# Window attention with a feed-forward layer: the sums of the value products move from SBUF to free columns of their PSUM bank

### What does this kernel compute?

```python
# 8x8 queries per window, 12x12 keys, 6 heads of 16, 1024 windows a picture, 2 pictures
qs = qs * SCALE
attn = jnp.einsum('bqd,bkd->bqk', qs, ks)
attn = attn + rel_pos_emb(qs, rel_height, rel_width)
attn = jax.nn.softmax(attn, axis=-1)
out = jnp.einsum('bqk,bkd->bqd', attn, vs)
...
x = x + conv(_ln_c(x))          # the attention with its projections
t = _to_tokens(x)
t = t + ffn(_ln_t(t))           # 96 -> 384 -> 96, values rounded to small floats
```

### What does the change do?

The sum of high and low columns is written to columns 204 to 299 of the bank that it is read from; the products occupy columns 0 to 203. The multiplication reads it there. The semaphore that says that a bank has been read is now raised by the multiplication and no longer by the reciprocal, and whoever waited for it waits for that.

```diff
-        o_sum = sb("o_sum", [128, 2, 6, DH], F32)
...
                 elif c == 6 and not first:
-                    pe.wait_ge(pv_sum, nth(a - 1, PAIRS, PAIRS - 1))
+                    pe.wait_ge(pv_out, nth(a - 1, PAIRS, PAIRS - 1))
                 elif c == 7 and not first:
-                    pe.wait_ge(pv_sum, nth(a - 1, PAIRS, PAIRS))
+                    pe.wait_ge(pv_out, nth(a - 1, PAIRS, PAIRS))
...
                 if j >= 2:
-                    pe.wait_ge(pv_sum, nth(i, PAIRS, j - 1))
+                    pe.wait_ge(pv_out, nth(i, PAIRS, j - 1))
...
-                nc.vector.tensor_reduce(o_sum[:, s, :, :],
+                o_sum = ps[:, 6 + s, 6 * VG:6 * VG + 6 * DH].rearrange("p (g d) -> p g d", d=DH)
+                nc.vector.tensor_reduce(o_sum,
                                         src[:, :, 0:2 * DH].rearrange("p g (v d) -> p g d v", v=2),
                                         axis=AX.X, op=ALU.add)
-                nc.vector.reciprocal(r_den[:, s, :], src[:, :, VG - 2]).then_inc(pv_sum, 1)
-                dve.wait_ge(pv_sum, nth(i, PAIRS, j + 1))
+                nc.vector.reciprocal(r_den[:, s, :], src[:, :, VG - 2]).then_inc(pv_den, 1)
+                dve.wait_ge(pv_den, nth(i, PAIRS, j + 1))
                 tt(o_sb[:, 2 * j:2 * j + 2, 0:48].rearrange("p w (g d) -> p w g d", d=DH),
-                   o_sum[:, s, :, :].rearrange("p (w g) d -> p w g d", w=2),
+                   o_sum.rearrange("p (w g) d -> p w g d", w=2),
                    r_den[:, s, :].rearrange("p (w g o) -> p w g o", w=2, o=1).to_broadcast([128, 2, 3, DH]),
                    ALU.mult).then_inc(pv_out, 1)
```

More of the change, by code:

```diff
@@ L177, in metaformer @@
         nm_stacked = sem("nm_stacked_first"), sem("nm_stacked_rest")
-        s_psum, exp_done, plo_pool, plo_dve, pv_psum, pv_sum, pv_out = map(
-            sem, ("s_psum", "exp_done", "plo_pool", "plo_dve", "pv_psum", "pv_sum", "pv_out"))
+        s_psum, exp_done, plo_pool, plo_dve, pv_psum, pv_den, pv_out = map(
+            sem, ("s_psum", "exp_done", "plo_pool", "plo_dve", "pv_psum", "pv_den", "pv_out"))
         oT_psum, oT_hi_done, oT_lo_done, op_psum, res_done = map(
@@ L666, in _ @@
             pe.wait_ge(exp_done, PAIRS * STRIPS)
-            pe.wait_ge(pv_sum, PAIRS * STRIPS)
+            pe.wait_ge(pv_out, PAIRS * STRIPS)
             outp(STRIPS - 1, with_next=False)
```

### What does the profiler show before the change?

The page is one execution under the profiler, slowest core; times in us unless marked ns, Lnnn a source line. Parts: engine busy times, 40 slices in busy tenths (PEclk is TensorE's granted clock), DMA queues, the critical chain, the costliest instruction groups (busy, mean ns, idle before and its releaser), DMA issues.

```text
span 7164.1 us, 252839 instructions
## 1 busy us (share of the span) xinstructions
PE 6261.8 (87%) x99852; PEld 3989.6 (56%) x99852; DVE 5698.3 (80%) x10799; ACT 4442.4 (62%) x6766; POOL 2516.0 (35%) x1995
## 2 busy tenths in 40 slices
PE   5888888888888988888888898888888888888988
PEld 3565555555655556555555565565555555655555
DVE  6788787887788877878878788787887887878877
ACT  4666666666666666666666666666666666666665
POOL 2233243342332433423334334233243342332433
PEclk9999999999999999999999999999999999999999
DMA  3433434334334333343343433433333334334332
GB/s 72 75 60 72 68 62 72 69 62 75 63 70 69 62 70 69 62 75 60 73 68 60 73 69 63 75 60 72 69 63 73 67 61 75 62 70 69 62 70 47
DMA packets 298059, 481.43 MB, mean 67 GB/s; under 512 B 80872, under 2 KB 241209, under 8 KB 284834
## 3 DMA queue, kind: packets, MB, share of 16 engines
q1 hardware_dynamic: 297218, 467.73, 36.3%
HBM read 133.62 MB, written 50.33 MB: 26 GB/s over the span
## 4 chain that ended last, share of the span: by engine, by line
PE 29%; DVE 26%; issue 24%; POOL 12%; ACT 7%; SPq 1%; DVEq 0%; DMA 0%; POOLq 0%; ACTq 0%
PE ps L326 12%; DVE arena L990 9%; POOL x_lo L1100 6%; DVE arena L934 5%; PE ps L585 5%; DVE o_sum L997 3%; DVE mx L956 3%; POOL z L1117 2%; ACT v_left L788 2%; POOL y_sb L1121 2%; DVE r L1049 2%; PE ps L605 2%; PE ps L570 2%; PE ps L626 1%; DVE r_den L1000 1%
## 5 line engine op out<-in xcount | busy, mean ns | idle before, releaser
L1110 POOL TENSOR_TENSOR arena<-arena 128x576 f16<-128x576 f32 x1024 | 1443.6, 1416 | 431.5 <-ACT arena L810 427.6
L810 ACT ACTIVATE arena<-ps 128x1152 f32<-128x1152 f32 x1024 | 1150.8, 1130 | 651.9 <-PE ps L514 623.2
L1117 POOL TENSOR_TENSOR z<-y,bq 96x512 f16<-96x512 f16 x256 | 292.1, 1141 | 3422.0 <-ACT y L861 3422.0
L956 DVE TENSOR_REDUCE mx<-ps 128x3 f32<-128x432 f32 x2048 | 1161.9, 601 | 342.4 <-PE ps L463 330.1
L783 ACT CAST arena<-ps 96x512 f16<-96x512 f32 (+2 forms) x1216 | 726.0, 602 | 845.4 <-PE ps L326 813.1
L934 DVE TENSOR_TENSOR arena<-ps,arena 96x512 f16<-96x512 f32 (+2 forms) x1216 | 774.5, 668 | 402.1 <-ACT arena L783 402.1
L990 DVE TENSOR_TENSOR arena<-arena 128x576 f16<-128x576 f32 x1024 | 903.9, 883 | 145.1 <-ACT arena L810 141.9
L463 PEld LDWEIGHTS ps<-k_stack,q_stack 106*64 106x64 f16 x12288 | 428.8, 113 | 1020.1 <-DVE mx L956 643.9
L533 PE MATMUL ps<-v_left,arena 128*64 128x66 f16 x6144 | 771.6, 210 | 177.6 <-DVE r_den L1000 116.4
L463 PE MATMUL ps<-k_stack,q_stack 106*64 106x144 f16 x12288 | 717.0, 240 | 164.9 <-DVE v_left L939 87.0
L538 PE MATMUL ps<-v_main,arena 128*64 128x33 f16 x12288 | 816.7, 187 | 0.0
(11 more groups left out here) (122 smaller groups left out, 14948.4 us busy)
## 6 DMA issues: line engine op xcount, KB each, us to landing
q_stack<-arena SPq DMA_DIRECT2D x1920, 64.0 KB, 2.3
k_stack<-arena SPq DMA_DIRECT2D x1152, 99.0 KB, 4.1
x_in<-in_x_strips SPq DMA_DIRECT2D x65, 1188.0 KB, 7.3
x_res<-in_x_queries SPq DMA_DIRECT2D x64, 768.0 KB, 5.8
y_strips<-y_sb SPq DMA_DIRECT2D x256, 192.0 KB, 2.2
q_stack<-arena SPq DMA_DIRECT2D x768, 48.0 KB
k_stack<-in_k_const SPq DMA_DIRECT2D x6, 371.2 KB, 12.5
q_stack<-nm_hi SPq DMA_DIRECT2D x64, 18.0 KB
```

The costliest lines, as they stand in the source:

```text
L810: activation(p32[j % NPS].rearrange("p (b n) -> p b n", b=3), ps[:, b:b + 3, 0:H * 64], ACT.Exp)\
L956: nc.vector.tensor_reduce(mx[g][:, 0:H * MP[g]].rearrange("p (g b h j) -> p g b h j", b=2, h=3, j=jg) [:, k // jg, half, :, k % jg], ps[:, ...
L1110: tt(p_lo[j % NPS][:, n:PN], p32[j % NPS][:, n:PN], hi[:, n:PN], ALU.subtract).then_inc(plo_pool, 1)
```

### How fast was the old version?

| | before |
|---|---|
| time, median of 3 runs | 7156.44 us (7150.27 to 7181.58) |
| profiled execution, its own time | 7166.05 us |
| its span | 7164.1 us |
| PE busy | 6261.8 us (87%) |
| DVE busy | 5698.3 us (80%) |
| ACT busy | 4442.4 us (62%) |
| POOL busy | 2516.0 us (35%) |

### What was predicted before the run?

Attention was taken as bound by a three-pair loop through TensorE, the exponential, GpSimd and L990: 5.37 + 0.26 - 0.2 - 0.1 = 5.33 us, 1.78 us a pair. Some 10 us less over 1,024 pairs gave 7155 us, range 7070 to 7220.

### Faster or slower?

The kernel now needs 0.66% less time.

The changed kernel takes 7120.26 us (median of 5 runs, 7114.31 to 7131.94) against 7156.44 us, so the change is worth 36 us by the medians (0.5%). The ratio over the runs of both kernels is 0.9934, 95% interval 0.9914 to 0.9954, and the two profiled executions, 7118.2 and 7164.1 us long, are 46 us apart. VectorE is 274 us less busy (5698.3 to 5424.0) and GpSimd 259 us more (2516.0 to 2774.7).

A forecast was written before the change was run, and what follows sets the result against it.

The forecast's parts named there:

- the sum: Attention, three pairs of windows: 5.37 + 0.26 - 0.2 - 0.1 = 5.33 us, or 1.78 us a pair.
- the later start of the value products: Attention, TensorE: value products wait for the multiplication's end instead of the reciprocal, adding 0.26 us per three pairs.
- some 10 us less: Whole kernel: the predicted saving over 1,024 pairs at 1.78 us a pair, within the error of the terms.
- held by GpSimd's subtraction: Attention, VectorE: multiplication L1002 takes 0.72 us while GpSimd works; one PSUM operand should bring about 0.26 us.
- held in the multiplication's place: Attention, VectorE: L990, also with two SBUF operands, gets held next, leaving about 0.1 us saved ahead of it.
- loses perhaps 0.2 us of its own hold: Attention, GpSimd: its 1.36 us subtraction starts later, overlaps L990 less and shortens by perhaps 0.2 us.
- a loop of three pairs: Attention: values, scores, exponential, GpSimd, L990 and back, taking 3 x 1.79 = 5.37 us before the change.
- A pair will take 1.78 us: Attention: predicted time per pair of windows with the change, from 5.33 us for three pairs, against 1.79 us before.
- The stretch that the sum was taken from: Attention before the change: a profile excerpt where successive L990 starts, 3030.86 and 3032.65, lie 1.79 us apart.

### Why the prediction came near, and which steps failed

The predicted 7155 us lay 35 us above the measured 7120.26, inside the range of 7070 to 7220. "Within 0.5%" had been the likeliest outcome, at 0.44; the gain of 0.5% by the medians and 0.7% by the ratio falls just outside it, into "faster by over 0.5%", at 0.28. The number came near by luck: of the terms of the sum, the one that set it against a gain, the later start of the value products, did not occur, and the limit that did take the gain back, TensorE's supply of instructions, was not in it. The sum's "some 10 us less", taken from the median of 7156.44 us, would have been 7146; 7155 is 10 us below the profiled execution.

The main cause of the outcome: in attention TensorE gets its instructions in blocks of 256, about two pairs of windows, works on one for 3.15 us and gets one every 3.6 to 4.0 us. The change frees VectorE, and the time comes back as TensorE waiting for instructions: its wait for the reciprocal (116.4 us) vanished, and its "issue" waits in the value products (waits in which the profile shows nothing that is waited for), all of them at ends of blocks, rose from 49.6 to 176.6 us. Shown by a run: with the low-part subtractions cut to 64 columns on both engines, which took another 667 us from VectorE and 1360 us from GpSimd, the kernel took 7120.85 us, the same. Not all of that came back at block ends (232.4 us): a wait for a copy of row maxima took 89.5 us, and the granted clock fell to 0.944 from 0.977 in the last eleven gaps between exponentials. And where fewer instructions a pair and a later input load had taken most of those stalls out of attention, the change was worth 3.67 us a strip (32 windows) in attention, against 0.30 us (28.48 to 28.18) as it stands; 0.22 against 0.05 us a pair where the granted clock was 1.00.

Point by point:

- The multiplication is held by GpSimd's subtraction, and would take 0.26 us with one operand in PSUM. Right: 257 ns in the median, from 716. That is 400 us less over the run (662.8 us to 1,024 x 0.257). The Trainium skill, page "SBUF — State Buffer", section "Who interferes with whom", says that a VectorE instruction with two inputs in SBUF contends with a GpSimd instruction that reads SBUF, and that one with at most one SBUF input (outside modes that use both ports) does not; the trace agrees for the multiplication, which with one operand in PSUM took at most 259 ns in 1,024 cases.
- VectorE's subtraction for the low part (L990) will be held in the multiplication's place. Right in kind: its median went from 746 to 951 ns. It paid back far less than all of it, 33 us (903.9 to 936.6 us busy).
- GpSimd's subtraction begins later and loses perhaps 0.2 us of its own hold. Wrong, and the other way: it went from a median of 1.35 to 1.66 us. With the change VectorE's subtraction for the same pair always begins 0.04 to 0.95 us ahead of it, where before it mostly began behind it (in 71% of the pairs); that this is the cause was not tested.
- TensorE starts the values 0.26 us later, behind the multiplication, and this travels round a loop of three pairs. This step failed. With the change no value product waited for the multiplication; VectorE had finished it 0.39 us or more (0.71 in the median) before TensorE began the values that reuse its bank.
- A pair will take 1.78 us. The mean of the last eleven gaps between a strip's exponentials is 1.78 us, but by luck and not for the reason given. The stretch that the sum was taken from went evenly at 1.79 us, held by VectorE; over all strips the mean was 1.81 us before, with uneven gaps already there. With the change pairs go at 1.43 us between block ends and at some 2.1 us across one. The loop that set the pace was the supply of instructions, which the sum did not have.

The gain, 36 us by the medians and 46 between the two traces: attention became shorter by 0.30 us a strip, some 20 us in 64; the rest of a strip by 0.39 us (81.71 to 81.31 us from a strip's last exponential to the next one's first), some 25 us. Why the rest became shorter was not tested.

### What carries over to other kernels?

Before pricing a faster engine, look at what the engine that waits for it will meet next: "issue" waits of a long unrolled stream that recurred every 256 instructions were its instruction supply here. Relief of other engines moved that pace little: from 1.79 to 1.74 and, with nearly all subtractions gone as well, 1.71 us a pair at a granted clock of 1.00. A stretch of a few pairs is not the stage: take the gaps of all strips, since an even pace in one may hide stalls in the next. Where blocks are the limit, fewer and wider instructions can be worth more than relief of other engines (245 us against nothing here), but they shift where the blocks end, and a block's end under a large load can cost more than they save.

### What did the runs show that had not been expected?

- A block of TensorE's instructions that falls due while the 1188 KB input load runs (238 GB/s, DMA 96% busy) arrived only after it: 4.2 us of standing still, then 3.4 us at a granted clock of 0.50. The stall went from attention when the load was issued later. The packet with the block started only as the load's last packets ended, 5.73 us after the block end before, where 1.25 us is the median with narrow products; what holds it in line was not tested further.
- Two engines that meet at SBUF need not gain when a third instruction leaves: GpSimd's subtraction became slower by 0.3 us (1347 to 1658 ns in the median) though VectorE now held SBUF operands for less time in all.
